# ScalarE's order in the message layer: the outgoing rows' root ahead of the node layer's bias

## The diff under test

ScalarE's function `first` of the stage is cut in three. `first` now ends with the scaling of the incoming rows; `turned` copies the turned rows out of PSUM; `hidden` adds the bias of the first node layer. In `slot`, the root of `ln_out`, for the group two back, stands between `turned` and `hidden`. The scaling of the outgoing rows stays behind the bias. No other engine's program changes, and nothing is added or left out.

```diff
                         ln_in.apply(act, got[b % TURN], h[b % 4], ACT.Relu, g, range(G, 2 * G))
+
+                    def turned(i, b, g):
+
                         act.wait_ge(s_turn, g + 1)
                         if reused(i, b, 1):
                             act.wait_ge(s_z, g)
                         fl = ht.rearrange("p r e -> p (r e)")
                         nc.scalar.activation(fl[:, 0:4 * P], bank[0][0:C, :], ACT.Copy)
                         nc.scalar.activation(fl[:, 4 * P:G * P], bank[1][0:C, 0:3 * P], ACT.Copy).then_inc(s_ht, 1)
+
+                    def hidden(i, b, g):
+
                         act.wait_ge(s_z, g + 1)
                         if reused(i, b, 1):
                             act.wait_ge(s_hid, g)
...
                     def slot(i, b, g):
                         if age(i, b, 0):
                             first(i, b, g)
+                            turned(i, b, g)
                         if age(i, b, 2):
                             ln_out.root(act, g - 2)
+                        if age(i, b, 0):
+                            hidden(i, b, g)
+                        if age(i, b, 2):
                             ln_out.apply(act, o[b % 2], o[b % 2], ACT.Identity, g - 2)
                         if age(i, b, 3):
                             act.wait_ge(s_out, g - 2)
```

## The program it belongs to

```python
def _L1_gnn_ref(x, edge_attr, W1n, b1n, W2n, b2n, W1e, b1e, W2e, b2e, res_w, dp_scale, gamma, beta, edge_index):
    ...
    def _mlp2(v, W1, b1, W2, b2):
        h = jax.nn.leaky_relu(v @ W1 + b1, negative_slope=SLOPE)
        return h @ W2 + b2
    num_nodes = x.shape[0]
    x_t = _mlp2(x, W1n, b1n, W2n, b2n)
    e_t = _mlp2(edge_attr, W1e, b1e, W2e, b2e)
    src, dst = (edge_index[0], edge_index[1])
    msgs = x_t[src] * e_t * dp_scale
    aggregated = jax.ops.segment_sum(msgs, dst, num_segments=num_nodes)
    out = x + aggregated * res_w
    mu = jnp.mean(out, axis=-1, keepdims=True)
    var = jnp.mean(jnp.square(out - mu), axis=-1, keepdims=True)
    return (out - mu) * jax.lax.rsqrt(var + EPS) * gamma + beta
...
h = jnp.maximum(_layernorm(x, axis=-1), 0.0)
x = x + _L1_gnn_ref(h, edge_attr_32, ..., edge_index)
```

## Where the time went without the edit

| what | value |
|---|---|
| median of 3 executions | 9309.45 us (9309.21 to 9319.24) |
| the profiled execution's own time | 9289.4 us |
| its span | 9287.7 us |
| VectorE busy in the span | 6317.5 us (68%) |
| GpSimd busy in the span | 6683.8 us (72%) |
| ScalarE busy in the span | 2573.6 us (28%) |
| TensorE busy in the span | 2007.5 us (22%) |

### Its profile

One profiled execution on the slowest core, in us unless ns is written; L12 is line 12 of the kernel. 1 busy time (PEld: TensorE's weight loads), 2 busy tenths in 40 slices (PEclk: granted clock), 3 DMA queues, 4 the chain that ended last, 5 costly groups with the idle time before them and its releaser, 6 DMA issues. The chain is left out here.

```text
span 9287.7 us, 75104 instructions
## 1 busy us (share of the span) xinstructions
PE 2007.5 (22%) x10154; PEld 1160.3 (12%) x10154; DVE 6317.5 (68%) x29224; ACT 2573.6 (28%) x7534; POOL 6683.8 (72%) x6679
## 2 busy tenths in 40 slices
PE   7599978640000000002344400000000000000000
PEld 4255534320000000001222200000000000000000
DVE  9799989842774444444777778989877898962222
ACT  0011111101220022222444445555432455530000
POOL 7777777777767777777776604777777777777777
PEclk9899999975555555555555555555555555555555
DMA  6222221223432222222222223333322333321110
GB/s 149 49 62 47 47 40 20 64 59 70 108 81 53 62 74 72 74 71 58 73 72 70 70 86 81 91 86 90 78 52 53 79 89 84 92 58 22 22 22 21
DMA packets 1016566, 616.19 MB, mean 66 GB/s; under 512 B 799773, under 2 KB 908124, under 8 KB 1016040
## 3 DMA queue, kind: packets, MB, share of 16 engines
q1 hardware_dynamic: 529320, 292.65, 12.2%
q0 software_dynamic: 213312, 215.45, 10.8%
q10 hardware_dynamic: 273536, 104.48, 4.2%
HBM read 344.29 MB, written 273.58 MB: 67 GB/s over the span
## 5 line engine op out<-in xcount | busy, mean ns | idle before, releaser
L1398 POOL DMA_INDIRECT work<-table,end_idx x3136 | 3072.0, 980 | 1375.2 <-issue 880.1
L1059 DVE SCALAR_TENSOR_TENSOR bank<-bank,same_run,work 128x64 f32<-128x64 f32 x3920 | 1124.5, 287 | 1425.8 <-DMA work<-table,end_idx 1424.5
L314 ACT ACTIVATE work<-work 128x64 f32<-128x64 f32 x4705 | 1600.8, 426 | 408.3 <-DVE work L305 408.3
L1077 PE MATMUL bank<-work,follows 128*128 128x64 f32 x20 | 6.9, 448 | 5374.2 <-DVE work L1073 5374.2
L1063 DVE SCALAR_TENSOR_TENSOR bank<-work,first_run,bank 128x64 f32<-128x64 f32 x3920 | 1096.1, 280 | 0.0
L1651 POOL DMA_INDIRECT acc<-nodes,work x784 | 783.8, 1000 | 315.6 <-issue 222.5
L682 POOL DMA_INDIRECT acc<-node_tab,acc x784 | 767.5, 979 | 258.2 <-issue 258.2
L300 ACT ACTIVATE work<-work 128x14 f32<-128x14 f32 (+2 forms) x535 | 113.7, 212 | 2981.7 <-DVE work L290 2534.7
L273 DVE BATCH_NORM_STATS2 work<-work 128x6 f32<-128x64 f32 x4705 | 633.8, 211 | 162.2 <-DMA work<-s_rec 139.8
L1077 PEld LDWEIGHTS bank<-work,follows 128*128 128x128 f32 x20 | 5.0, 311 | 5375.8 <-DVE work L1073 5375.8
L773 PE MATMUL bank<-work 128*128 128x392 f16 x1552 | 516.5, 333 | 0.0
(11 more groups left out here) (211 smaller groups left out, 7243.7 us busy)
## 6 DMA issues: line engine op xcount, KB each, us to landing
table<-work SPq DMA_DIRECT2D x336, 224.0 KB, 2.0
work<-table,end_idx POOLq DMA_INDIRECT x3136, 2.5
nodes<-zeros ACTq DMA_DIRECT2D x8, 3136.0 KB
work<-lowrow SPq DMA_DIRECT2D x196, 128.0 KB, 3.0
work<-in_x SPq DMA_DIRECT2D x56, 448.0 KB, 3.3
nodes<-work ACTq DMA_DIRECT2D x56, 448.0 KB, 3.6
work<-nodes SPq DMA_DIRECT2D x56, 448.0 KB, 4.8
nodes_out<-work SPq DMA_DIRECT2D x56, 448.0 KB, 2.8
```

What stands on the lines that cost most here:

```text
L314: ins = nc.scalar.activation(to[:, j, :], rows[:, j, :], func, scale=self.r[:, j:j + 1], bias=self.b[:, j:j + 1])
L1059: nc.vector.scalar_tensor_tensor(self.at(t), self.at(t - 1), same_run[:, self.a, t:t + 1], rows[:, k, :], ALU.mult, ALU.add).then_inc(self ...
L1398: nc.gpsimd.indirect_dma_start(got[b][:, k, :], None, source, bass.IndirectOffsetOnAxis(ap=end_idx[:, a, t:t + 1], axis=0)).then_inc(got_i ...
```

## On the chip

The edit saved 1.2% of the run time.

| what | before | after |
|---|---|---|
| median of 4 executions | 9312.79 us | 9204.96 us |
| profiled execution | 9289.4 us | 9205.2 us |
| its span | 9287.7 us | 9203.5 us |

The ratio is 0.9883, with a 95% interval of 0.9866 to 0.9900: 107.8 us, or 1.2%, came off, and the interval allows 93 to 125 us. The forecast was 9217 us, 92 us off.

What follows compares the result with a forecast made beforehand. The prediction took GpSimd's gathers to bound the stage once VectorE's wait for the root was gone. 78 us of idle time plus 14 us of lag made 92 us: 9309.5 - 92 = 9217 us, range 9195 to 9248 us.

Steps and rivals of the forecast that it cites:

- What paced the stage before: VectorE's program paces the stage, standing still 4.74 us a slot for ScalarE's root: 213.7 us in 45 slots.
- Root and bias after the change: In ScalarE's order, root directly after the copies, bias at most some 0.2 us later; VectorE's slot from 19.7 to about 15.4 us.
- What takes over: GpSimd's 784 gathers bound the stage next, at 1006.3 us or 17.97 us a group, so not all the wait can go.
- The idle time of GpSimd that goes: Of 93.1 us, mostly waits for VectorE's index copies, 10 us at the start and 5 us between groups stay: 78 us gained.
- the forecast's own floor: GpSimd's gathers, 783.8 us plus 222.5 us of issue, need 1006.3 us or 17.97 us a group.
- The gathers' own time: GpSimd's 784 gathers were counted at an unchanged 783.8 us, within 17.97 us a group including issue.
- The forecast's way to a slower kernel: Denser VectorE makes each of 784 gathers a quarter microsecond dearer: 196 us, ending near 9413 us; slower had chance 0.03.
- VectorE's lag behind the landings: VectorE uses gathered rows some 14 us after landing; once gathers bound the stage, this vanishes, another 14 us at its end.

## Review

### Why the prediction was right, and where its sizes were off

**What paced the stage before: right.** The forecast said that VectorE stood still 4.74 us in each slot of 19.6 us (a slot is the time of one of the stage's 56 groups) for the root of the outgoing rows' norm, which ScalarE took only after it had waited 3.44 us for TensorE and added the bias. With the root put between the two halves of the bias, 0.53 us earlier, the stage became 27.4 us shorter and the kernel 30.0 us faster; 56 slots times 0.53 us is 29.7 us.

**The main cause of the outcome** is that ScalarE now takes this root ahead of its wait for TensorE. VectorE's wait for it fell from 213.7 us in 45 slots to 1.2 us, and the stage passed from VectorE's pace, 19.59 us a slot, to that of the gathers, 17.66 us. The stage lost 108.1 us, the kernel 107.8 us.

**Root and bias after the change: right.** The root follows the copies at once, the bias comes hardly later, and VectorE has to wait for the bias just once, 1.5 us, where the pipeline drains. In one slot of 17.74 us VectorE waited 2.42 us for gathered rows, so without this wait it would need 15.3 us; 15.4 was expected.

**What takes over: right.** The forecast held that the gathers would pace the stage, and so only part of the 4.74 us could be had. With one gather of the 14 left out, the old order gained 3.4 us in the stage and the new one 69.6 us.

**The idle time of GpSimd that goes: 78 us forecast, 58.7 measured.** The forecast began with 93.1 us of waits for VectorE's index copies and kept 10 us for the stage's start and 5 us for a rest. Both were too small. The wait ahead of the very first gather, which stays, is 18.3 us: between the first and last start the gathers' idle time is 1080.2 - 782.9 = 297.3 us, of 315.6 in all. And each of the other 53 waits that are put down to VectorE holds the 0.305 us that lie ahead of every gather anyway, 16.2 us. Then 93.1 - 18.3 - 16.2 = 58.6 us, the measured 58.7 but for rounding. With these 16.2 us the forecast's own floor would have been 18.26 us a group and not 17.97.

**The gathers' own time: taken as fixed at 17.97 us a group, and this step failed.** Their busy time fell by 34.0 us, a term missing from the sum, and the slot became 17.66 us, shorter than the floor in the forecast. A gather that starts while VectorE runs a wide instruction with two operands in SBUF takes longer by what is left of that instruction, less some 0.13 us: on average 0.63 us longer with 0.76 left, where it met VectorE's combination of gathered rows in the kernel before. There such meetings added 43.7 us in all. In the new order VectorE starts on a gathered group when its last gather has landed, which is 0.1 us after another gather's start, and its combination of 1.09 us ends just before the next start, 1.25 us after the last; VectorE's other wide instructions follow in step with it. So most of the meetings are gone, and 9.7 us are left. Delays of VectorE by 0.47, 0.85 and 1.34 us, put in ahead of the combination in the changed kernel, moved the gathers' busy time from 749.8 to 769.9, 790.3 and back to 752.0 us, and the stage along with it. The forecast's way to a slower kernel, gathers made dearer by a denser VectorE, thus named a real effect with the wrong sign: here the phase of the two engines decided, and the gathers became cheaper although VectorE's work became denser.

**VectorE's lag behind the landings: 14 us forecast, 13.7 measured.** Before, the last gather's start was 16.2 us ahead of the use, and after 2.5 us. The drain of the pipeline, not in the sum, gave 1.7 us more.

Together: 58.7 + 34.0 + 13.7 + 1.7 = 108.1 us, where 92 had been expected. Two sizes were off in opposite directions: with the gathers as dear as before only some 74 us would have come off. That 9217 us came within 0.15% of the measured 9205 is in part luck.

### What to carry to other kernels

In a pipeline of engines that run their programs in order, look at each short instruction that another engine waits for, and ask which wait in front of it has nothing to do with it. Here a root of 0.20 us stood behind 3.44 us of waiting for TensorE, and its place in the program cost 108 us over the stage's 56 slots. Then find the next floor before the gain is counted, and don't take its length as fixed: the gathers needed 18.26 us a group before and 17.66 after. When the idle waits that will vanish are summed up, take off the gap that every instruction of that kind has anyway, and the wait before the first one.

### What the runs showed of the hardware

An indirect gather issued by GpSimd takes 0.94 us in this stage (the median of 784), and up to 1.86 us when it starts inside one of VectorE's wide instructions with two SBUF operands. It is held until some 0.13 us before that instruction's recorded end: 0.34 us longer with 0.46 us left, 0.71 with 0.83. A wide instruction of VectorE that starts after the gather has started doesn't lengthen it (the combination 0.1 us behind, or 0.16 us, with the gather at 0.94 us) and isn't held by it either (the combination at 1.09 us), nor does one with an operand in PSUM lengthen a gather (54 gathers with 0.25 us of it left). A small copy of VectorE that starts inside a gather is held to the gather's end (50 of 51 in the changed kernel with over 0.2 us of the gather left, 0.35 us each in place of 0.16). A delay of VectorE of 0.85 us that it had time for cost 41.5 us in the stage, and one of 1.34 us only 3.7 us. A chain of single-column writes on VectorE, each released by a semaphore of the one before, ran at 0.12 us a link.
